# Ternary network of a fused model: the rounding moves to ScalarE, and TensorE transposes the float32 sum with the rounding constant still in it

**Profiler page.** One profiled execution on the slowest core, in us unless ns is written; L12 is line 12 of the kernel. 1 busy time (PEld: TensorE's weight loads), 2 busy tenths in 40 slices (PEclk: granted clock), 3 DMA queues, 4 the chain that ended last, 5 costly groups with the idle time before them and its releaser, 6 DMA issues. The chain is left out here.

```text
span 4923.9 us, 68399 instructions
## 1 busy us (share of the span) xinstructions
PE 3925.4 (80%) x23926; PEld 3253.9 (66%) x23926; DVE 2971.4 (60%) x5172; ACT 1709.8 (35%) x2346; POOL 1573.6 (32%) x962
## 2 busy tenths in 40 slices
PE   7999998289488887887896998755688888881997
PEld 3787887288467776776893555433577776771997
DVE  2666565377544544454666778788566666666553
ACT  0656653144133333333102434323233333320433
POOL 0100000343565536653103555400555454431010
PEclk9999997589788888998797999978787777775998
DMA  2000000455200000000000000000000000000000
GB/s 66 2 1 1 1 1 1 139 187 190 85 11 1 0 0 8 1 0 18 0 0 34 1 0 0 0 0 0 9 1 1 1 1 1 1 1 13 13 9 31
DMA packets 46740, 102.33 MB, mean 21 GB/s; under 512 B 12681, under 2 KB 31609, under 8 KB 40313
## 3 DMA queue, kind: packets, MB, share of 16 engines
q1 hardware_dynamic: 38542, 83.81, 5.1%
q0 software_dynamic: 7904, 13.29, 0.9%
q10 hardware_dynamic: 88, 2.52, 0.2%
HBM read 80.55 MB, written 19.01 MB: 20 GB/s over the span
## 5 line engine op out<-in xcount | busy, mean ns | idle before, releaser
L1553 POOL TENSOR_TENSOR diff_km<-diff_kt,diff_own 128x1824 fp32r<-128x1824 f32 x128 | 412.3, 3245 | 248.8 <-PE diff_ps L1633 248.7
L2373 POOL TENSOR_TENSOR gla_taken<-gla_state,gla_qt 128x456 f32<-128x456 f32 x256 | 278.9, 1101 | 280.6 <-DVE gla_state L2604 190.8
L2604 DVE TENSOR_TENSOR_SCAN gla_state<-gla_at,gla_ps 128x460 f32<-128x460 f32 x256 | 268.2, 1095 | 30.7 <-PE gla_ps L2432 8.4
L1656 PEld LDWEIGHTS diff_po<-diff_v,diff_pt 114*114 114x114 f32 x2048 | 256.0, 203 | 45.7 <-ACT diff_pt L1757 44.9
L1656 PE MATMUL diff_po<-diff_v,diff_pt 114*114 114x17 f32 x2048 | 262.9, 266 | 27.5 <-ACT diff_pt L1757 27.5
L1633 PE MATMUL diff_ps<-diff_km,diff_qt 128*114 128x456 f32 x768 | 249.6, 495 | 43.6 <-DVE diff_p L1819 32.1
L2441 PE MATMUL gla_po<-gla_taken,gla_place 128*128 128x456 f32 x512 | 243.3, 559 | 0.0
L1633 PEld LDWEIGHTS diff_ps<-diff_km,diff_qt 128*114 128x114 f32 x768 | 187.8, 253 | 81.2 <-issue 45.7
L1757 ACT ACTIVATE diff_pt<-diff_pp 114x456 f32<-114x456 f32 x256 | 133.3, 547 | 311.4 <-PE diff_pp L1644 311.3
L494 PE MATMUL rff_pa<-rff_cosines 128*114 128x114 f32 x1024 | 200.9, 280 | 26.2 <-ACT rff_cosines L572 26.2
L1553 POOL TENSOR_TENSOR gqa_km<-gqa_kt,gqa_own 128x912 fp32r<-128x912 f32 x128 | 214.6, 1713 | 10.4 <-PE gqa_ps L1633 9.7
(11 more groups left out here) (572 smaller groups left out, 9788.3 us busy)
## 6 DMA issues: line engine op xcount, KB each, us to landing
blocks_w<-in_top_w SPq DMA_DIRECT2D x44, 1024.0 KB, 6.7
top_xd<-first_zero SPq DMA_DIRECT2D x1, 5632.0 KB, 18.4
blocks_x<-top_xd SPq DMA_DIRECT2D x22, 256.0 KB, 4.2
top_yd<-blocks_y POOLq DMA_DIRECT2D x22, 256.0 KB, 4.2
xmoe_w<-in_xmoe_w SPq DMA_DIRECT2D x16, 256.0 KB, 2.8
out<-resid SPq DMA_DIRECT2D x1, 3648.0 KB
patches<-in_patches SPq DMA_DIRECT2D x8, 444.0 KB, 3.3
blocks_b<-in_top_b SPq DMA_DIRECT2D x22, 128.0 KB, 3.5
```

The costliest lines, as they stand in the source:

```text
L1553: last = pool.tensor_tensor(masked_part[:, n % 2, x:x + nh, :], src.unsqueeze(1).to_broadcast([P, nh, T]), own[:].unsqueeze(2).to_broadcas ...
L1656: last = pe.matmul(po[:T, 0, x * (DH + 1):(x + 1) * (DH + 1)], pt[:T, n % 2, x, :], v1[:T, parity, j, head, :], start=True, stop=True)
L2373: pool.tensor_tensor(taken[:, w % 4], state[:, w % 4, :, 1:], qt[:, q, w // DH], ALU.mult).then_inc(taken_ready, 1)
L2604: dve.tensor_tensor_scan(state[:, w % 4].rearrange("p j t -> p (j t)"), at[:, q, w // DH].rearrange("p j t -> p (j t)"), ps[:, w % 4, :G * ...
```

**Old kernel.**

| what | value |
|---|---|
| median time | 4926.84 us |
| profiled execution, span | 4923.9 us |
| busy over the span: PE, DVE, ACT | 80%, 60%, 35% |
| `multiply` (L2828), first and last of 32 start | 3219.7 us, 3450.1 us |
| stretch 3250 to 3450 us: DVE, PE, ACT busy | 179.32, 117.83, 57.56 us of 200.00 |
| `multiply` starts in one group (j = 1, 2, 3, 0, 1) | 3319.98, 3327.71, 3333.03, 3338.68, 3349.51 us |
| granted clock between the first two of these, and between the third and fourth | 0.50, 1.00 |

**Reference program.**

```python
def _L2_ffn_ref(x, w_gate, w_up, w_down):       # x (32, 114, 256), inner width 1024
    def _weight_quant(w):
        scale = 1.0 / jnp.clip(jnp.mean(jnp.abs(w)), 1e-05)
        return jnp.clip(jnp.round(w * scale), -1.0, 1.0) / scale
    def _act_quant(x):
        scale = 127.0 / jnp.clip(jnp.max(jnp.abs(x), axis=-1, keepdims=True), 1e-05)
        return jnp.clip(jnp.round(x * scale), -128.0, 127.0) / scale
    def _bitlinear(x, w):
        return jnp.einsum('bsi,oi->bso', _act_quant(x), _weight_quant(w))
    gate = jax.nn.silu(_bitlinear(x, w_gate))
    up = _bitlinear(x, w_up)
    return _bitlinear(gate * up, w_down)
h = h + _L2_ffn_ref(_layernorm(h, axis=-1), L2_ffn_w_gate, L2_ffn_w_up, L2_ffn_w_down)
```

**Patch.** VectorE keeps the largest absolute values and the scales of a row or token and no longer rounds. ScalarE computes `scale * x + 1.5 * 2^23` in float32 (new `round_rows` and `round_inner` on ScalarE). TensorE transposes this float32 sum against the float32 identity, and ScalarE's copy out of PSUM adds the negative constant and writes bfloat16. The transposed rows of the next group and the transposed inner values share two banks `pi`, so the inner transposes of step j = 2 wait until the group's copy is done. The gate and up products get a semaphore each: the SiLU waits for the gate product alone, and the next gate product for the SiLU alone. The factor 1/127 moves into the size, which saves one small VectorE instruction per image.

```diff
                     for k in range(KD):
                         for j in range(G):
-                            last = pe.transpose(px[:, 0, k * BANK + j * T:k * BANK + (j + 1) * T],
-                                                xh[:T, j, k * P:(k + 1) * P], identh[:T, :T])
+                            last = pe.transpose(pi[:, k, j * T:(j + 1) * T],
+                                                zr[:T, j, k * P:(k + 1) * P], c.ident[:T, :T])
                     last.then_inc(xt_sum, 1)
+
+                def product(n, weight, j):
+                    for f in range(2):
+                        for k in range(KD):
+                            last = pe.matmul(pg[:T, 2 * n + f, :], xt[:, k, j * T:(j + 1) * T],
+                                             weight[:, k, f * BANK:(f + 1) * BANK],
+                                             start=k == 0, stop=k == KD - 1)
+                    return last
 
                 def open_up(r, g, j):
                     if j == 0:
                         pe.wait_ge(xt_ready, g + 1)
+                    pe.wait_ge(swish_ready, r + 1)
+                    product(0, gate, j).then_inc(gate_sum, 1)
                     pe.wait_ge(inner_used, r + 1)
...
-                    last.then_inc(gate_sum, 1)
-
-                def turn(r, j):
+                    product(1, up, j).then_inc(up_sum, 1)
+
+                def turn(r, g, j):
                     pe.wait_ge(i_ready, r + 1)
                     pe.wait_ge(it_ready, r + 1)
+                    if j == 2:
+                        pe.wait_ge(xt_ready, g + 2)
                     for f in range(NF):
-                        last = pe.transpose(pi[:, 0, f * P:f * P + T], ih[:T, j % 2, f * P:(f + 1) * P],
-                                            identh[:T, :T])
+                        last = pe.transpose(pi[:, f // 4, f % 4 * T:(f % 4 + 1) * T],
+                                            ir[:T, j % 2, f * P:(f + 1) * P], c.ident[:T, :T])
                     last.then_inc(it_sum, 1)
...
+                def round_rows(g):
+                    act.wait_ge(grid_ready, g + 1)
+                    for j in range(G):
+                        last = act.activation(zr[:T, j, :], z[:T, j, :], ACT.Identity,
+                                              bias=shift[:T, 0:1], scale=grid[:T, j:j + 1])
+                    last.then_inc(x_ready, 1)
...
+                def round_inner(r, j):
+                    act.wait_ge(igrid_ready, r + 1)
+                    act.activation(ir[:T, j % 2, :], inner[:T, j % 2, :], ACT.Identity,
+                                   bias=shift[:T, 0:1], scale=igrid[:T, j % 2:j % 2 + 1]).then_inc(i_ready, 1)
 
                 def turned(r, j):
                     act.wait_ge(it_sum, r + 1)
                     act.wait_ge(y_sum, r + 1)
-                    act.activation(it[:, j % 2], pi[:, 0, :].rearrange("p (f n) -> p f n", n=P)[:, :, :T],
-                                   ACT.Copy).then_inc(it_ready, 1)
+                    act.activation(it[:, j % 2].rearrange("p (c f) t -> p c (f t)", c=2), pi[:, :, :N],
+                                   ACT.Identity, bias=shift[:, 1:2]).then_inc(it_ready, 1)
 
                 def group(g, final):
                     for j in range(G):
@@ -2767,9 +2786,13 @@
                         elif not final:
                             swishes(r + 1, g + 1, 0)
                         if j == 2 and not final:
+                            round_rows(g + 1)
+                        round_inner(r, j)
+                        if j == 2 and not final:
                             features(g + 1)
                         turned(r, j)
...
                 def multiply(r, j):
-                    dve.wait_ge(swish_ready, r + 1)
+                    dve.wait_ge(swish_ready, r + 2)
+                    dve.wait_ge(up_sum, r + 1)
...
                     link.after(dve.tensor_reduce(isize[:T, n:n + 1], x, AX.X, ALU.max, apply_absolute_value=True))
-                    link.after(dve.tensor_scalar(isize[:T, n:n + 1], isize[:T, n:n + 1], TINY, None, ALU.max))
-                    dve.tensor_scalar(iback[:T, n:n + 1], isize[:T, n:n + 1], factor[:T, 2:3], None, ALU.mult)
-                    link.after(dve.reciprocal(igrid[:T, n:n + 1], isize[:T, n:n + 1]))
-                    link.after(dve.tensor_scalar(igrid[:T, n:n + 1], igrid[:T, n:n + 1], LEVELS, None, ALU.mult))
-                    link.after(dve.tensor_scalar(x, x, igrid[:T, n:n + 1], ROUND, ALU.mult, ALU.add))
-                    dve.tensor_scalar(ih[:T, n, :], x, ROUND, None, ALU.subtract).then_inc(i_ready, 1)
+                    link.after(dve.tensor_scalar(isize[:T, n:n + 1], isize[:T, n:n + 1], TINY, 1.0 / LEVELS,
+                                                 ALU.max, ALU.mult))
+                    dve.tensor_scalar(iback[:T, n:n + 1], isize[:T, n:n + 1], mean[:T, 2:3], None, ALU.mult)
+                    dve.reciprocal(igrid[:T, n:n + 1], isize[:T, n:n + 1]).then_inc(igrid_ready, 1)
```

More of the change, by code:

```diff
@@ L2654, in ternary_network @@
         factor = c.sb(st, "bit_factor", [P, 3])
-        identh = c.sb(st, "bit_identh", [P, P], BF16)
+        shift = c.sb(st, "bit_shift", [P, 2])
         z = c.sb(st, "bit_z", [P, G, D])
-        xh = c.sb(st, "bit_xh", [P, G, D], BF16)
+        zr = c.sb(st, "bit_zr", [P, G, D])
         xt = c.sb(st, "bit_xt", [P, KD, N], BF16)
@@ L2662, in ternary_network @@
         inner = c.sb(st, "bit_inner", [P, 2, FF])
-        ih = c.sb(st, "bit_ih", [P, 2, FF], BF16)
+        ir = c.sb(st, "bit_ir", [P, 2, FF])
         it = c.sb(st, "bit_it", [P, 2, NF, T], BF16)
@@ L2667, in ternary_network @@
         pg = c.banks(st, "bit_pg", 4)
-        px = st.enter_context(nc.psum_tensor("bit_px", [P, 1, 2 * BANK], BF16))
-        pi = st.enter_context(nc.psum_tensor("bit_pi", [P, 1, 2 * BANK], BF16))
+        pi = c.banks(st, "bit_pi", 2)
         py = c.banks(st, "bit_py", 2)
[L2671 to L2674, removed]
+        (means, mean_sum, prep_s, ready, grid_ready, x_ready, xt_sum, xt_ready, gate_sum, up_sum, swish_ready,
+         inner_used, back_ready, igrid_ready, i_ready, it_sum, it_ready, y_sum, done, link_loop, link_last) = c.sems(
+            "means mean_sum prep ready grid_ready x_ready xt_sum xt_ready gate_sum up_sum swish_ready "
+            "inner_used back_ready igrid_ready i_ready it_sum it_ready y_sum done link_loop link_last", "bit")
         with nc.Block() as block:
@@ L2727, in group @@
                         if j == 2 and not final:
+                            pe.wait_ge(it_ready, r + 1)
                             features(g + 1)
-                        turn(r, j)
+                        turn(r, g if not final else -1, j)
                         close(r, j)
@@ L2740, in _ @@
                 act.sem_inc(it_ready, 1)
-                act.activation(identh[:], c.ident[:], ACT.Copy).then_inc(ready, 1)
+                act.sem_inc(swish_ready, 1)
+                act.wait_ge(ready, 1)
+                def round_rows(g):
[4 more added lines that the diff above has]
+                    last.then_inc(x_ready, 1)
                 def features(g):
                     act.wait_ge(xt_sum, g + 1)
-                    act.activation(xt[:], px[:, 0, :].rearrange("p (k n) -> p k n", k=KD)[:, :, :N],
-                                   ACT.Copy).then_inc(xt_ready, 1)
+                    act.activation(xt[:], pi[:, :, :N], ACT.Identity, bias=shift[:, 1:2]).then_inc(xt_ready, 1)
                 def swishes(r, g, j):
@@ L2751, in swishes @@
                     act.wait_ge(gate_sum, r + 1)
-                    act.wait_ge(inner_used, r + 1)
+                    if not (isinstance(g, int) and r < 2):
+                        act.wait_ge(inner_used, r)
                     act.activation(swish[:T, j % 2, :], pg[:T, 0:2, :].rearrange("p n d -> p (n d)"), ACT.Silu,
                                    scale=back[:T, j:j + 1]).then_inc(swish_ready, 1)
+                def round_inner(r, j):
+                    act.wait_ge(igrid_ready, r + 1)
+                    act.activation(ir[:T, j % 2, :], inner[:T, j % 2, :], ACT.Identity,
+                                   bias=shift[:T, 0:1], scale=igrid[:T, j % 2:j % 2 + 1]).then_inc(i_ready, 1)
                 def turned(r, j):
@@ L2769, in group @@
                         if j == 2 and not final:
+                            round_rows(g + 1)
+                        round_inner(r, j)
+                        if j == 2 and not final:
                             features(g + 1)
                         turned(r, j)
+                round_rows(0)
                 features(0)
@@ L2793, in _ @@
                 prep.after(dve.tensor_scalar(wt[:].rearrange("p n f -> p (n f)"), flat_w, 1.0, None, ALU.min))
-                dve.tensor_scalar(factor[:], mean[:], 1.0 / LEVELS, None, ALU.mult)
                 dve.memset(size[:], 0.0)
+                dve.memset(shift[:, 0:1], ROUND)
+                dve.memset(shift[:, 1:2], -ROUND)
```

(9 more changed lines are left out.)

**Effect.** Change in run time: +0.46%.

The changed kernel takes 4951.62 us, median of 14 runs (4933.9 to 4969.65), the kernel before 4926.31 us (4910.65 to 4942.36): ratio 1.0046, 95% interval 1.0032 to 1.006, so it is 0.5% slower. The profiled execution of the changed kernel was the fastest of its 14. It spans 4932.3 us against 4923.9 us, so the two traces show less of the loss than the medians.

The account below looks back on a forecast made before the run. VectorE was taken to bound the stage (busy 179 of 200 us), then a new loop. Groups of 32.2 us, +2.7 for seven and 3 us for the last, gave +22 us: 4948 us, between 4922 and 4972.

Parts of the forecast that it names:

- +22 us: Whole kernel: seven groups at +2.7 us each and 3 us for the last one, giving 4948 us.
- VectorE paces the stage, and the change frees 60 us of it: VectorE, busy 179 of 200 us in the stage, loses about 60 us in all if it still set the pace.
- The 0.75, 0.69 and 0.15 us an image: Two rounding passes and a scale taken off VectorE for every image, stated as about 6.6 us a group.
- A new loop of 6.6 us a step: SiLU, rounding, transposes, copy, close and half the product in series: 6.6 us with hand-overs, against 5.3 to 5.7 before.
- The group comes to 29.9 us at full clock: A group of the changed kernel, laid out by hand with TensorE at full clock, takes 29.9 us.
- Half clock adds 2 to 3 us a group: After TensorE's long idle in step j = 0, half clock adds 2 to 3 us, making a group 32.2 us.
- The group before is 29.5 us: A group of the kernel before the change takes 29.5 us.
- 2.7: Each of seven groups gets 2.7 us longer, at 32.2 us a group against 29.5 us.
- Against it: TensorE stays at full clock and the rounding hides in VectorE's time, 26 us a group, 4900 us: Strongest way to the other side: TensorE warm, ScalarE's rounding hidden, group 26 us, kernel 4900 us; faster had chance 0.12.

**Why the prediction was right.**

The prediction said 4948 us, within 4922 to 4972, from +22 us; measured were 4951.6 us, +25 us. The network takes its 32 images in eight groups of four, j = 0 to 3; "stage" is again the time from the first to the last `multiply` of the network, one for each image. Full clock of TensorE is 2.4 GHz, half clock 1.2 GHz.

**The main cause.** ScalarE's rounding, above all that of the next group's rows, stands in one chain with the SiLU, the transposes, the copy, the close and the gate product. At full clock this takes back what VectorE was spared, and TensorE at half clock then adds the loss. The numbers: with both roundings back on VectorE and everything else kept, the stage took 216.0 us instead of 243.6, and the kernel was 0.31% faster than before (0.14% to 0.48%) instead of 0.46% slower. With only the rows' rounding on ScalarE it took 249.9 us and the kernel was 0.39% slower. With products added that nothing reads, to keep TensorE's clock up, the stage of the changed kernel took 223.6 us (granted clock 0.99) and that of the kernel before 221.2 us (0.94). So at nearly equal clock the change costs 2.4 us, and 10.8 of the 13.2 us that the two profiles differ by go with the clock: 20.0 us in the changed kernel, 9.2 us in the kernel before. The 2.4 us are rather too small, since the kernel before reached 1.00 only from its third group on; in the groups where both ran at 1.00 the change costs 0.89 us each. With its second group at 28.95 us in place of 30.56 us the difference would be 4 us (an estimate).

Where the work went at full clock, in the later groups of the two kernels with added products, from the `multiply` of image j to the next:

| us | j = 0 | j = 1 | j = 2 | j = 3 | group |
|---|---|---|---|---|---|
| kernel before, full clock | 10.83 | 7.73 | 5.06 | 5.33 | 28.95 |
| changed kernel, full clock | 10.74 | 3.89 | 5.72 | 9.48 | 29.84 |

**"VectorE paces the stage, and the change frees 60 us of it."** The removed work is there: VectorE is busy 62 us less in the stage. (The 0.75, 0.69 and 0.15 us an image come to 6.4 us a group and not to the 6.6 us stated.) In the table the column j = 1, where VectorE had the most of it, fell from 7.73 to 3.89 us. It did not carry to the end, because the column j = 3 rose by 4.15 us: there the rounding of the next rows, their transposes and their copy stand in series with the rest of the chain.

**"A new loop of 6.6 us a step."** The loop was SiLU, rounding, float32 transposes, copy, close and the next gate product in series. It is in the trace, from SiLU to SiLU, at 6.5 us. Its terms were a little off and cancelled: rounding 1.23 us for 1.05, copy 1.02 for 0.93, float32 transposes 1.00 us for 1.2. The four row passes took 2.06 us for an estimate of 1.5. The Trainium skill, "ScalarE: Activation LUTs", section "What ACT_TABLE_LOAD costs", gives a pass with immediate scale and bias 186 ns + 0.833 ns per element, about 93 ns more for each per-partition operand, and 93 ns of overlap between neighbours. An estimate by that page is 1225 ns for the inner rounding and 2.06 us for the four row passes; the trace agrees, with 1231 ns and 2.06 us. The copy agrees too: the page's 946 ns without and 1039 ns with the bias operand stand beside 927 and 1021 ns measured.

**"The group comes to 29.9 us at full clock."** With the clock held up it was 29.84 us, from SiLU to SiLU 6.47 + 6.39 + 7.59 + 9.39 us: two steps of the new loop, one in which the rounding must wait for VectorE, late from the normalization of the next rows, and one with these rows' rounding, transposes and copy. The wait in the third:

```profile
3378.93 1.24 ACT L2783 ACTIVATE bit_ir<-bit_inner,bit_shift,bit_igrid 114x1024 f32<-114x1024 f32 x1 [1.09 <-DVE bit_igrid L2868]
```

**"Half clock adds 2 to 3 us a group."** As an average that was fair (2.3 us over the six groups after the first), as a mechanism it was not. In two groups half clock ran through most of the transposes, closes and products of steps j = 1 and j = 2; they took 35.0 and 35.2 us, over 5 us more than at full clock. In the four others it held only one close and the products behind it, in or just behind the long VectorE step, and they took 30.4 to 30.7 us, 0.5 to 0.9 us more. The prediction had tied half clock to the long wait in step j = 0 and given every group the same addition.

**"The group before is 29.5 us."** This was one group. The average over the six groups after the first is 30.6 us, and in the changed profile 32.1 us, so the difference is 1.5 us a group where the prediction had 2.7.

**The closeness of +22 to +25 us is in part not shown.** The one trace of the changed kernel is of its fastest execution, and its stage is only 13.2 us longer than before. By the measured ratios the changed kernel took some 23 us more than the kernel before, 38 us more than with the roundings back on VectorE and 33 us more than with the added products, where the stages of the traces differ by 13, 28 and 20 us. It looks as if its usual execution loses about 10 us more in this stage than the one traced, with more groups of 35 us. This is argued only: the fastest executions had a mean granted clock of 0.854 to 0.855 and the two longest 0.847, but no second trace was kept, and the kernel before, too, spreads over 32 us.

**"Against it: TensorE stays at full clock and the rounding hides in VectorE's time, 26 us a group, 4900 us."** The first half was worth much: with TensorE kept at full clock the changed kernel took 4912.9 us, 0.22% faster than before (0.03% to 0.42%). The rounding did not hide, and the group stayed at 29.84 us.

What stays open: why two of the experiments, with less work on the loop (bfloat16 transposes) or a shorter one (rounding ahead of the SiLU), had more groups at half clock than the changed kernel; and why the kernel before with the added products was not measurably faster over the whole, though its stage was 9 us shorter.

**What to carry to other kernels.**

Moving a pass from the busiest engine to an idle one can lose if the idle engine's instruction order puts it on a chain: write the chain from one iteration's first instruction to the next one's out, engine by engine, and count every pass that stands in it. TensorE, where it waits between short bursts in that chain, should be priced at both clocks, and a kernel with added products that nothing reads, placed where they delay nothing, tells about how much of a stage is the clock. Here the separate semaphores for the two products, alone, were the part of the change that paid: 0.31% (0.11% to 0.51%). With the roundings back on VectorE as one pass instead of two, and all else kept, the gain was the same 0.31%, so the pass saved added nothing that these runs could show.

**What the runs showed of the hardware.**

- ScalarE took 912 elements per partition in 0.93 us with the plain copy, from a bfloat16 PSUM tile, and in 1.02 us with a bias operand, from bfloat16 and float32 PSUM tiles alike.
- Eight transposes of 114 x 128 took 1.00 us in float32 and 0.57 us in bfloat16 at full clock, 1.75 and 0.96 us at half clock.
- The clock fell after short bursts, not only after long waits: in the changed kernel after 1.89 us of products, a wait of 1.5 us, 1.00 us of transposes and a wait of 1.1 us, the close took 1.95 us (at 3353.19 us). One group earlier 2.77 us of products, the same two waits and the same 1.00 us of transposes were followed by a close of 1.08 us (at 3322.84 us), so the two waits alone do not decide it. With the waits filled the granted clock over 225 us was 0.99 instead of 0.82.
